# A transformer block on one core: the projection's tile in four like quarters, some loads behind it, and gate and up over 512 columns

### Which function is being tuned?

```python
x = L0_attn_idx                                   # (4, 1024, 256) f32
xn = _layernorm(x)                                # over the last axis
# attention: 16 heads of 16, causal
q, k, v = split_heads(xn @ Wq + bq), split_heads(xn @ Wk + bk), split_heads(xn @ Wv + bv)
scores = where(causal, einsum('bhqd,bhkd->bhqk', q, k) / sqrt(16), -inf)
attn_out = merge(einsum('bhqk,bhkd->bhqd', softmax(scores), v)) @ Wo + bo
# mixture of 8 experts, the best 2 for each row
top, selected = top_k(xn @ Wr, 2);  p = softmax(top)
for e in range(8):
    w_e = where(selected == e, p, 0).sum(-1, keepdims=True)
    g = clip(silu(xn @ Wg[e]), -7, 7)
    ffn_out += ((g * (xn @ Wu[e])) @ Wd[e]) * w_e
return x + attn_out + ffn_out
```

### Which lines change?

The loops of the projection are written out. A tile becomes four like quarters: TensorE does one query or key unit and one value group in each, with the next tile's transposes behind the second; ScalarE one first part, a quarter of the normalising two tiles ahead and one second part; VectorE one remainder, one value group and a quarter of the statistics three tiles ahead. The stores of normalised rows move from ScalarE's queue to SyncE's. Four of eight experts and two of three first stacks are loaded in the route phase. Gate and up of an expert tile are two matmuls of 512 columns instead of four of 256.

```diff
 @block.sync                                       # projection
+            store_rows(0)
             for n in range(NSUP):
                 for u, (q, k) in enumerate(units):
                     sp.wait_ge(part2_ready, 4 * n + u + 1)
                     sp.dma_start(parts_view[q, k, par][:, it], part[:, par, :, q, k]).then_inc(stored[par], 16)
-                sp.wait_ge(xn_stored[n], 16)
-                sp.wait_ge(w_lo_ready, 4)
-                load_expert(sp, a, n, m["we"][:, n], m["experts_loaded"])
-                if n in (3, 5):
+                    if u == 0 and n + 1 < NSUP:
+                        store_rows(n + 1)
+                if n < EXPERTS_EARLY:                          # 4
+                    for i in range(n + 1):
+                        sp.wait_ge(xn_stored[i], 16)
+                    sp.wait_ge(w_lo_ready, 4)
+                    load_expert(sp, a, n, m["we"][:, n], m["experts_loaded"])
+                if n == EXPERTS_EARLY:
                     for i in range(2):
                         sp.wait_ge(stored[i], 16 * len(units))
                     for p in range(len(Q_PARTS)):
-                        load_stack(sp, m, parts_dram, n // 2 - 1, p)
+                        load_stack(sp, m, parts_dram, 0, p)
...
 @block.scalar
+            for n in range(NSUP):
+                for u in range(len(units)):
+                    first_part(n, u)
+                    if n + 2 < NSUP:
+                        normalise(n + 2, u)
+                    if u == 1 and n + 1 < NSUP:
+                        second_part(n, 0)
+                        hi(n + 1)
+                    elif u:
+                        second_part(n, u - 1)
+                if n + 3 < NSUP:
+                    root(n + 3, (n + 3) % 2)
+                second_part(n, len(units) - 1)
...
 @block.vector
+            for n in range(NSUP):
+                for u in range(len(units)):
+                    if u == 2 and n + 1 < NSUP:
+                        lo(n + 1)
+                    remainder(n, u)
+                    values(n, u)
+                    if n + 3 < NSUP:
+                        statistics(n + 3, u)
+                if n + 3 < NSUP:
+                    scales(n + 3)
...
 @block.tensor
+            for n in range(NSUP):
+                pe.wait_ge(lo_ready, n + 1)
+                for u, (q, k) in enumerate(units):
+                    wait(pe, rest_ready, 4 * n + u - 3)
+                    for i, (w, v, c) in enumerate(terms):
+                        last_mm = nc.tensor.matmul(ps_qk[:, q, k], w[:, c, q * C + k * P:q * C + (k + 1) * P],
+                                                   v[:, par, c], start=(i == 0), stop=(i == len(terms) - 1))
+                    last_mm.then_inc(qk_in_psum, 1)
+                    wait(pe, v_ready, SUP * n + u - 1)
+                    for i, (w, v, c) in enumerate(terms):
+                        last_mm = nc.tensor.matmul(ps_v[:, u % 2, :C + E], v[:, par, c, u * P:(u + 1) * P],
+                                                   w[:, c, 2 * C:3 * C + E], start=(i == 0), stop=(i == len(terms) - 1))
+                    last_mm.then_inc(v_in_psum, 1)
+                    if u == 1 and n + 1 < NSUP:
+                        transposes(n + 1)
...
 @block.sync                                       # route phase
-            for part in range(len(Q_PARTS)):
-                load_stack(sp, m, parts_dram, 2, part)
+            for n in range(1, STACKS):
+                for part in range(len(Q_PARTS)):
+                    load_stack(sp, m, parts_dram, n, part)
+            for e in range(EXPERTS_EARLY, E):
+                load_expert(sp, a, e, m["we"][:, e], m["experts_loaded"])
...
-UP = [expert_slots(v) for v in (0.36, 0.52, 0.68, 0.84)]
+UP = [expert_slots(v) for v in (0.4, 0.76)]
...
             def up(k, i, e):
-                last = nc.tensor.matmul(ps_gu[:, k % 2, I * side:I * (side + 1)], xt[:, k % 2, c], w_moe[:, e, c, I * side:I * (side + 1)],
-                                        start=c == 0, stop=c == KC - 1)
+                last = nc.tensor.matmul(ps_gu[:, k % 2], xt[:, k % 2, i], w_moe[:, e, i, :2 * I], start=i == 0, stop=i == KC - 1)
```

More of the change, by code:

```diff
@@ L115, in project_phase @@
         slices = [slice(0, C), slice(C, 2 * C), slice(2 * C, WO)]
[L117 to L122, removed]
         @block.sync
@@ L146, in _, with store_rows @@
                 load_x(n)
+            def store_rows(n):
+                sp.wait_ge(xn_ready, SUP * (n + 1))
+                sp.dma_start(xn_view[:, n:n + 1], x_all[:, n:n + 1]).then_inc(xn_stored[n], 16)
+            store_rows(0)
             for n in range(NSUP):
@@ L159, in _ @@
                     for p in range(len(Q_PARTS)):
-                        load_stack(sp, m, parts_dram, n // 2 - 1, p)
+                        load_stack(sp, m, parts_dram, 0, p)
+            for n in range(NSUP):
+                sp.wait_ge(xn_stored[n], 16)
         @block.scalar
@@ L173, in root, with normalise @@
                 nc.scalar.activation(std[:, par], mv[:, par, :, 1], ACT.Sqrt, bias=m["eps"][:, 0:1]).then_inc(std_ready, 1)
[L175 to L182, removed]
+            def normalise(n, j):
+                if j == 0:
+                    act.wait_ge(shift_ready, n + 1)
+                nc.scalar.activation(x_all[:, n, j], x_all[:, n, j], ACT.Identity, scale=rstd[:, n % 2, j:j + 1],
+                                     bias=shift[:, n % 2, j:j + 1]).then_inc(xn_ready, 1)
@@ L183, in hi, with first_part @@
+            def hi(n):
                 act.wait_ge(xt_in_psum, n + 1)
                 wait(act, v_in_psum, SUP * (n - 1))
-                nc.scalar.activation(xt_hi[:, par], ps_xt[:], ACT.Copy).then_inc(hi_ready, 1)
-                act.dma_start(xn_view[:, n:n + 1], x_all[:, n:n + 1]).then_inc(xn_stored[n], 16)
-            def second_part(n, par, u):
+                nc.scalar.activation(xt_hi[:, n % 2], ps_xt[:], ACT.Copy).then_inc(hi_ready, 1)
+            def first_part(n, u):
+                q, k = units[u]
+                act.wait_ge(qk_in_psum, 4 * n + u + 1)
+                wait(act, stored[n % 2], 16 * len(units) * (n // 2))
+                nc.scalar.activation(part[:, n % 2, 0, q, k], ps_qk[:, q, k], ACT.Identity,
+                                     bias=m["qk_bias"][:, q, k:k + 1]).then_inc(part0_ready, 1)
@@ L189, in second_part @@
+            def second_part(n, u):
                 q, k = units[u]
                 act.wait_ge(rest_ready, 4 * n + u + 1)
[L191 to L209, removed]
+                nc.scalar.activation(part[:, n % 2, 1, q, k], rest[:, q, k], ACT.Copy).then_inc(part1_ready, 1)
@@ L210, in _ @@
+            root(0, 0)
             weights(0)
+            for j in range(SUP):
+                normalise(0, j)
             weights(1)
-            root(0, 0)
-            normalise(0, 0)
+            root(1, 1)
             weights(2)
-            root(1, 1)
-            hi(0, 0)
-            normalise(1, 1)
+            hi(0)
+            for j in range(SUP):
+                normalise(1, j)
             weights(3)
+            root(2, 0)
             act.wait_ge(bias_loaded, 16 * 4)
-            for it in range(NSUP // 2):
-                body(it, it == NSUP // 2 - 1)
+            for n in range(NSUP):
[11 more added lines that the diff above has]
+                second_part(n, len(units) - 1)
@@ L232, in low_weights, with statistics, scales @@
                                             ALU.subtract).then_inc(w_lo_ready, 1)
[L234 to L245, removed]
+            def statistics(n, j):
+                if j == 0:
+                    dve.wait_ge(x_loaded[n % 2], 16 * (n // 2 + 1))
+                    wait(dve, mv_ready, n)
+                last = nc.vector.bn_stats(stats[:, j], x_all[:, n, j])
+                if j == SUP - 1:
+                    last.then_inc(stats_ready, 1)
+                    dve.wait_ge(stats_ready, n + 1)
+                    for i in range(SUP):
+                        last = nc.vector.bn_aggr(mv[:, n % 2, i], stats[:, i])
+                    last.then_inc(mv_ready, 1)
+            def scales(n):
+                par = n % 2
                 dve.wait_ge(std_ready, n + 1)
@@ L250, in scales, with lo @@
                                                op0=ALU.mult, op1=ALU.mult).then_inc(shift_ready, 1)
-            def lo(n, par):
+            def lo(n):
                 dve.wait_ge(hi_ready, n + 1)
[L254 to L278, removed]
@@ new lines, in lo, with remainder @@
+                nc.vector.tensor_tensor(xt_lo[:, n % 2], ps_xt[:], xt_hi[:, n % 2].bitcast(F32), ALU.subtract).then_inc(lo_ready, 1)
+            def remainder(n, u):
+                q, k = units[u]
+                dve.wait_ge(part0_ready, 4 * n + u + 1)
+                wait(dve, part2_ready, 4 * (n - 1) + u + 1)
+                nc.vector.scalar_tensor_tensor(out=rest[:, q, k], in0=ps_qk[:, q, k],
```

(77 more changed lines are left out.)

### What does the profiler show before the change?

How to read it: one execution, slowest core, us unless ns; L and a number is a source line. 1 busy time by engine, 2 the same in 40 slices (tenths; PEclk the granted TensorE clock), 3 DMA queues, 4 the chain that set the end, 5 groups by cost and what they waited for, 6 DMA issues and landing times.

```text
span 1012.7 us, 16824 instructions
## 1 busy us (share of the span) xinstructions
PE 871.6 (86%) x5074; PEld 470.1 (46%) x5074; DVE 607.3 (60%) x1881; ACT 547.6 (54%) x1272; POOL 406.3 (40%) x494
## 2 busy tenths in 40 slices
PE   4578817898799999999999999999999888989877
PEld 3567701222255555555555555555555333444334
DVE  3555468887566565656556565656556576777323
ACT  4554610366456555555555655555555565666663
POOL 4323417578143433433243333333342334434453
PEclk9897965699899999999999999999999999999997
DMA  7569980013515225161614326161622536563352
GB/s 242 175 204 220 262 220 2 2 22 56 74 38 98 53 63 89 44 103 46 94 48 81 68 55 98 39 100 43 100 53 48 115 96 135 122 142 110 111 156 84
DMA packets 101255, 98.98 MB, mean 98 GB/s; under 512 B 39969, under 2 KB 80161, under 8 KB 101169
## 3 DMA queue, kind: packets, MB, share of 16 engines
q1 hardware_dynamic: 87952, 74.70, 34.3%
q0 software_dynamic: 8992, 19.03, 7.4%
q10 hardware_dynamic: 4224, 4.19, 1.3%
HBM read 63.00 MB, written 34.48 MB: 96 GB/s over the span
## 4 chain that ended last, share of the span: by engine, by line
PE 58%; DVE 7%; ACT 6%; DMA 6%; issue 5%; SPq 2%; POOL 1%; ACTq 0%; DVEq 0%; POOLq 0%
PE ps_gu L1111 13%; PE ps_o L1093 12%; PE ps_s L1079 10%; PE ps_ring L1053 8%; PE ps_gu L1126 7%; DVE masked_out L931 3%; DMA we<-heads_scratch 2%; ACT prob L910 2%; PE ps_ring L1063 2%; PE ps_gu L1161 1%; PE ps_x L1120 1%; ACT slot_out L873 1%; PE ps_x L1103 1%; ACT sx L856 1%; DMA ids<-slots_scratch 1%
## 5 line engine op out<-in xcount | busy, mean ns | idle before, releaser
L910 ACT ACTIVATE prob<-ps_s 128x512 f32<-128x512 f32 (+3 forms) x768 | 364.9, 494 | 326.6 <-PE ps_s L1079 322.0
L931 DVE CUSTOM_DVE_ANT_0 masked_out<-ps_ring,mask_b 128x256 bf16<-128x256 f32 (+3 forms) x512 | 233.6, 488 | 147.1 <-PE ps_ring L1053 138.8
L1079 PE MATMUL ps_s<-q_stack,k_stack 99*128 99x512 bf16 (+3 forms) x768 | 254.1, 338 | 22.5 <-ACT prob L910 17.9
L1053 PE MATMUL ps_ring<-k_stack,q_stack 96*128 96x512 bf16 (+3 forms) x768 | 238.6, 346 | 23.4 <-PEq L387 11.3
L929 DVE TENSOR_REDUCE neg_max<-ps_ring 128x1 f32<-128x512 f32 x256 | 171.6, 688 | 81.0 <-PE ps_ring L1053 75.4
L1111 PE MATMUL ps_gu<-we,sx 128*128 x576 | 172.3, 391 | 12.8 <-ACT sx L856 12.1
L1093 PE MATMUL ps_o<-prob,v_ext 128*32 128x512 f32 (+3 forms) x1536 | 168.9, 513 | 0.1
L1079 PEld LDWEIGHTS ps_s<-q_stack,k_stack 99*128 99x128 bf16 x768 | 74.5, 98 | 151.7 <-ACT prob L910 94.3
L833 POOL TENSOR_SCALAR_AFFINE_SELECT prob<-prob 128x512 f32<-128x512 f32 x128 | 81.4, 641 | 148.9 <-ACT prob L910 148.3
L787 POOL DMA_INDIRECT y_scratch<-slot_out,ids x72 | 72.2, 1002 | 141.4 <-ACT slot_out L873 100.0
L1053 PEld LDWEIGHTS ps_ring<-k_stack,q_stack 96*128 96x128 bf16 x768 | 71.8, 99 | 104.3 <-DVE neg_max L929 29.2
(11 more groups left out here) (157 smaller groups left out, 1014.1 us busy)
## 6 DMA issues: line engine op xcount, KB each, us to landing
parts_scratch<-part SPq DMA_DIRECT2D x32, 384.0 KB, 3.2
q_stack<-parts_scratch SPq DMA_DIRECT2D x96, 128.0 KB, 5.9
k_stack<-parts_scratch SPq DMA_DIRECT2D x96, 128.0 KB, 6.5
we<-y_scratch SPq DMA_DIRECT2D x32, 256.0 KB, 2.8
we<-in_x SPq DMA_DIRECT2D x8, 512.0 KB, 4.6
xn_scratch<-we ACTq DMA_DIRECT2D x8, 512.0 KB, 4.5
we<-in_x SPq DMA_DIRECT2D x32, 128.0 KB, 2.2
out<-we SPq DMA_DIRECT2D x32, 128.0 KB, 1.7
```

What stands on the lines that cost most here:

```text
L910: nc.scalar.activation(prob[:, s % P_SETS, h, :w], ps_s[:, U % S_BANKS, :w], ACT.Exp, scale=SCALE).then_inc(exp_done, 1)
L931: last = nc.vector.tensor_tensor_reduce(masked_out[:, slot, w * r:w * (r + 1)], src[:, r], m["mask_b"][:, SW - w:], -1.0, -MASKED, ALU.add ...
L1053: last = nc.tensor.matmul(ps_ring[:, slot, w * r:w * (r + 1)], q_stack[:PR, n % STACKS, h + r, P * j:P * (j + 1)], k_stack[:PR, n % STACKS ...
L1079: nc.tensor.matmul(ps_s[:, U % S_BANKS, :w], k_stack[:SR, n % STACKS, h, P * i:P * (i + 1)], q_stack[:SR, n % STACKS, h, first:first + w], ...
```

### How long did it take before?

| | |
|---|---|
| median of three runs (lowest, highest) | 1012.52 us (1008.93, 1013.06) |
| profiled execution: its own time, its span | 1014.49 us, 1012.7 us |
| busy TensorE (PE), VectorE (DVE), ScalarE (ACT), GpSimd (POOL) | 871.6, 607.3, 547.6, 406.3 us |
| stores of the parts | 32 of 384 KB |
| loads of stacks back from DRAM, all groups | 192 of 128 KB |
| expert loads between 30 and 153 us | 24 of 256 KB |
| stores of normalised rows, loads of x | 8 and 8 of 512 KB |

### Faster or slower?

Faster: a run takes 4.5% less time than it did.

The changed kernel took 968.23 us in the median of four runs (963.83 to 974.25), the kernel before 1012.79 us (1008.93 to 1013.42). The ratio is 0.9551, with a 95% interval of 0.9514 to 0.9588: about 45 us less, where 25.5 were forecast. The profiled execution of the changed kernel took 963.83 us; its span is 962.1 us.

The account below looks back on a forecast made before the run. The prediction took the projection to be bound by an order, not an engine, with DMA limiting the gain once reordered. It summed 1012.5 - 22 (front end) - 3 (gate and up) = 987 us, range 974 to 1000.

Parts of the forecast that it names:

- the netting of gate and up to 3 us: Core phase: a later first slot saves some waits for the turned tile, coarser pieces give some back; 3 us net.
- The idle for a value bank: Projection: TensorE stands 2.97 us a tile until VectorE frees a bank; without it 10.1 us a tile, some 32 us less.
- The DMA ceiling: Projection: DMA, 0.99 busy at 264 GB/s, binds; about 26 MB end near 102 to 106 us instead of 128; 22 us.
- The route phase as cover: Route phase: 25 us of VectorE's serial chain covers the 6.3 MB of moved transfers, which need about 24 us.
- the term of 22 us: Front end: the projection ends earlier, limited by DMA; 22 us, all on the path, since everything behind waits for the route.
- Gate and up: Core phase: 512 columns bring little, since narrow matmuls already stream the same columns without a gap for weights; 3 us net.
- the term for the places: Core phase: gate and up's later first slot may save PE's waits for the turned tile, less coarser pieces' cost; 3 us net.
- The strongest way to the other side: Core phase: 0.86 us pieces make PE wait 0.4 us in each of 72 tiles, DMA denies projection gain; about 1040 us.

### Why was the prediction right in direction and wrong in size?

The time fell by about 45 us, from 1012.8 to 968.2 us, and has two causes. The larger is the front: the rewritten projection tile and the moved loads start the core phase 26.7 us earlier (127.12 us instead of 153.80). The other is the new places of gate and up in the core phase, about 18 us. Over seven of the 16 groups of attention, where the traces resolve it, 11.7 of 13.3 us came from the first gate and up matmul of an expert tile standing later. The prediction had 22 and 3 us. So it missed some 19 us, about 15 of them in gate and up and 5 in the front. The step that failed most is the netting of gate and up to 3 us.

**The idle for a value bank, right in size, its cause half seen.** The prediction said that TensorE's idle of about 3 us a tile comes from the order of VectorE's work (all four remainders, then the value banks), counted 10.1 us a tile without it and 32 us in all. Measured: 9.38 us a tile instead of 14.7, and the waits for a value bank fell from 24.0 to 3.6 us. (The 10.1 held two matmuls at the lower clock, and twice the tail of a last matmul, which overlaps the next.) With the moved loads put back and the rewritten tile kept, most tiles still took 9.38 us and the core phase began at 132.20 us: the rewritten tile gives 21.6 us.

The order of VectorE is only part of the cause. The kernel before had the same order in its last two tiles, and TensorE stood only 0.50 us in each; the seventh took 9.37 us:

```profile
110.61 0.48 PE L358 MATMUL ps_qk<-xt_hi,w_hi 128*128 128x512 f32 x1
...
118.42 0.39 PE L367 MATMUL ps_v<-w_hi,xt_hi 128*128 128x264 f32 x1 [0.50 <-DVE logits L277]
...
119.98 0.40 PE L358 MATMUL ps_qk<-xt_hi,w_hi 128*128 128x512 f32 x1
```

In these two tiles ScalarE has no later tile to normalise and VectorE no statistics to take. In a tile with the long idle ScalarE normalised four blocks in one piece between its second and third first part, and VectorE's third remainder waited for that part (ScalarE first, then VectorE):

```profile
87.46 2.07 ACT L178 ACTIVATE we<-we,shift,rstd 128x256 f32<-128x256 f32 x4
```

```profile
90.22 0.75 DVE L268 SCALAR_TENSOR_TENSOR rest<-ps_qk,qk_bias,part 128x512 f32<-128x512 f32 x1 [2.67 <-ACT part L203]
```

That points to the work for later tiles, done in one piece, for most of the idle: without it 0.50 of some 3 us is left. The change cuts that work into quarters as well. No run alters one of the orders alone, so the shares are read from the traces and not shown by a run. That the projection's end moved by 33 us, near the 32 counted, is partly luck: the start of the second tile came 13.0 us earlier, the next five tiles gave 25.7 us, the seventh nothing, and the last took 5.3 us longer than before.

Part of the gain is the clock. Before, the granted clock fell from 2.4 to 1.2 GHz around the idles (0.80 to 0.93 of full in the stretches from 25 to 127 us), and most value matmuls behind an idle of 3 us started 0.22 us apart instead of 0.12; after, it was 1.00 from 25 to 80 us. The Trainium skill, in "TensorE: Matmul & The Clock Gate" (Part 1: The HAM clock gate), says that the default state is throttled and that activity releases it; the trace agrees, 1.2 GHz (0.50) in the route phase where TensorE is nearly idle and 2.4 GHz where it runs without a stop.

**The DMA ceiling, wrong as a bound.** The prediction took the 264 GB/s at a busy share of 0.99 as the most that DMA can do, and let the projection end at 102 to 106 us, which it counted as 22 us. It ended sooner: VectorE emptied the last value bank at about 96.8 us, 33 us before its former 130.0. From 25 to 60 us the DMA engines moved 320 GB/s at a share of 0.96. The busy share says that transfers were under way, not that no more would go through. The bytes were counted well, 26.6 MB up to 99 us where 26 were forecast, and the mean rate up to there was 269 GB/s; 26 MB at 250 to 265 GB/s take 98 to 104 us, so the end came out near by a rate that did not bind. TensorE, busy without a stop, set the pace up to 80 us. DMA held only the last tile, where ScalarE waited 5.8 us for a store of parts and TensorE idled 3.6 us. The Trainium skill, in "DMA: Bandwidth & Descriptors" (Specifications), gives about 358 GB/s as the limit of one core's HBM traffic; the trace of the changed kernel goes beyond it, with up to 386 GB/s in a fortieth of the first 99 us, and the measurement decides.

**The route phase as cover, wrong.** The prediction let 25 us of VectorE's chain hide 6.3 MB of loads (1.6 MB of them had been loaded in that phase before). The 25 us are the width of the stretch that was read; the chain takes 17.3 us from its first step to its last, before and after. And the phase ends only when SyncE has issued its loads too. Five issues of expert loads in a row, from 112.97 us on and with the loads ahead of them still under way, took 1.6 to 2.9 us each; the last load was issued by 126.6 us, and VectorE had been done at 119.06 us. With the four late experts issued behind that point, the core phase started at 118.00 us. So 33 us gained at the projection's end became 26.7: two errors that partly cancel, and the term of 22 us came out near by that.

**Gate and up, wrong by a factor of six.** The form was judged rightly: two narrow matmuls stream as long as a wide one. With four narrow matmuls in the two new slots, the seven groups (4 to 11, ninth score matmul to ninth) took 389.7 us, with the wide ones 389.2. What failed is the term for the places, which netted "saves some waits" against "gives some back" to 3 us. With gate and up put back whole, the same groups took 402.5 us as before the change (402.6), and the ratio to the kernel before rose from 0.9551 to 0.9732, about 18 us. With the old four narrow matmuls and only the first moved from 0.36 to 0.4 of an expert's gap, a later slot in 27 of 72 tiles, they took 390.8 us, so this one number gives 11.7 of the 13.3 us.

TensorE had asked for the turned tile up to half a microsecond before ScalarE had copied it: 27 waits, 12.1 us in all. That wait stood in the profile before. ScalarE came late because it was busy: in the seven groups of the kernel before it had no idle ahead of any of its 56 copies, and what it did just before was an exponential or the copy of an earlier tile's result. TensorE is the bound there (busy 376.56 of 389.24 us in these groups after the change), so each such wait counts in full. It counts for more than the list shows: the listed wait fell from 9.4 to 3.2 us with the first matmul moved alone, but the distance from the start of the matmul before to a tile's first gate and up matmul fell by 11.8 us over the 56 tiles, as much as the groups gained. The cost feared from coarse pieces was small: waits for exponentials rose from 7.8 to 9.8 us in the seven groups.

**The strongest way to the other side** was the coarse pieces together with a projection that DMA keeps from gaining, at about 1040 us. Those 2.0 us are all that was seen of the first, and the projection's end came 33 us earlier.

### What carries over to other kernels?

On the engine that bounds a phase, list its short waits by cause and add them up: twenty-seven waits of half a microsecond and less were worth more here than the wider matmul, and a place one slot later in 27 of 72 tiles removed most of them. Measure such waits from start to start of the matmuls: the list of waits showed only about half of what they cost. An engine that empties its banks in another order than the filling engine fills them, or stands behind a piece of work for later tiles, costs the idle and then the clock behind it. When loads move to another phase, look at who must have issued them before the next phase may begin, not only at whether their bytes fit under it.

### What did the runs show of the hardware?

A DMA share near 1 is no measure of throughput: 0.99 went with 264 GB/s before, 0.96 with 320 GB/s and 1.02 with 212 GB/s after. A row of loads from SyncE's queue was issued every 0.47 us at first (24 loads of stacks), and then, with these still under way, up to 2.9 us went by for one issue, although SyncE's program in that phase waits for none of these loads to land.

The sum of busy time can fall without any time being saved. Gate and up cost TensorE 172.3 us of busy time before and 151.1 us after; with four narrow matmuls in the same two slots it is 152.4 us. Groups of instructions that stand apart each count the tail that overlaps their successor, so fewer groups count less of it. From start to start nothing had changed: two narrow matmuls together took 0.87 us, a wide one 0.86 us.

One thing stays open. Kernels whose seven groups agree within 1.6 us differ more in the whole time: the ratio to the kernel before is 0.9551 with wide matmuls, 0.9581 with two narrow pairs in the same slots, and 0.964 with the first of four narrow matmuls moved alone, up to 9 us. The intervals overlap. In the four profiles with narrow matmuls more of the time behind the seven groups passed at the lower granted clock (means of 0.93 to 0.97, against 0.98 in the three with wide ones). Each is one execution. The profiled one of the changed kernel was the fastest of its four, with a mean granted clock of 0.954 over the whole span; its other three had 0.939 to 0.947, and the narrow pairs had 0.940 to 0.946. So the first place is shown for the groups and not for all of the 18 us, and whether the wide form has a part in the rest was not settled.
